# Eight-core decoder layers: scores from the transposed tiles and a query-key product in place of keys

### Which function is being tuned?

```python
x = x + layernorm(attn0(layernorm(x)))       # a block-masked 512x512 product
x = x + layernorm(ffn0(layernorm(x)))        # silu(gate + b) * (up + b), 1376 wide, then down + b
x = x + layernorm(attn1(layernorm(x)))
x = x + layernorm(ffn1(layernorm(x)))        # quantized, for the core's own 128 tokens
...
qkv = x @ Wqkv + bqkv                        # x is 512 tokens x 512, Wqkv is 512 x 384
q, k, v = split(qkv, 3)                      # 128 features each, one head
attn = softmax(q @ k.T / sqrt(128))
out = attn @ v @ Wo + bo
```

### What does the change do?

The keys are no longer computed. The query of tile 0 is projected in its transposed form (128 columns), multiplied by the transposed key weights (12 matmuls of 128 columns), split, and multiplied by the transposed tiles (24 matmuls of 256 columns), on top of a bias product (6 of 256). Each tile's v is a product of its own of 128 columns, with two matmuls that add the bias of v ahead of it; v of tiles 1 to 3 comes behind the scores. The key weights are loaded once more and transposed on TensorE in the first feed-forward together with the bias of v (6 transposes), between units 12 and 13. To free two banks for that, units 12 and 13 put gate and up into halves of one bank, and their silu waits for both. The cast of the last layer's tile `NI + 7` on ScalarE moves from ahead of the exponential to behind the cast of the last two v tiles.

```diff
+PACKED = LAST_A - 1, LAST_A
...
+        def bv_bank(part):
+            return ring[:, 3, part * P:(part + 1) * P]
+        def unit_bank(u, a):
+            if u in PACKED:
+                return ring[:, u - PACKED[0], 2 * a * P:2 * (a + 1) * P]
+            return ring[:, 2 * (u % 2) + a, toks(*UNITS[u][1:])]
...
+        def q_bank():
+            return ring[:, 3, 0:P]
         def values(h):
...
+            return ring[:, 2 * h, 0:2 * P]
         def score_bank(h):
...
+            return ring[:, 2 * h + 1]
...
+            sp.dma_start(wk_full[:].rearrange("p (k m) -> p k m", k=KC),
+                         w_qkv.rearrange("p (k a m) -> p k a m", k=KC, a=3)[:, :, 1]).then_inc(wk_loaded, 16)
...
+            pool.wait_ge(wkT_hi_ready, 1)
+            G.tensor_tensor(wkT_all(wide_lo), wk_full[:].rearrange("p (k m) -> p k m", k=KC),
+                            f32(wkT_all(wide_hi)), ALU.subtract).then_inc(wkT_lo_ready, 1)
+            pool.wait_ge(wkT_lo_ready, 1)
             pool.wait_ge(gate_lo_ready, EARLY)
             set_bias_row(NU - 1)
-            for t0, t1 in HALVES:
-                for name in ("ffn0", "in2"):
-                    root(name, t0)
-                    root(name, t1 - 1)
+            root("ffn0", 0)
+            root("ffn0", 1)
+            root("in2", 0)
+            root("in2", 1)
+            root("ffn0", 2)
+            root("ffn0", 3)
+            pool.wait_ge(q_hi_ready, 1)
+            pool.wait_ge(q_full_ready, 1)
+            G.tensor_tensor(qT_lo[:], q_full, f32(qT_hi[:]), ALU.subtract).then_inc(q_lo_ready, 1)
+            root("in2", 2)
+            root("in2", 3)
...
+                if u in PACKED:
+                    act.wait_ge(up_ready, u + 1)
+                S.activation(sil[par][:, t0 // 2:t1 // 2], by_half(unit_bank(u, 0)), ACT.Silu, bias=bg[:, i:i + 1]).then_inc(silu_done, 1)
...
+                if u == LAST_A - 1:
+                    act.wait_ge(wk_transposed, 1)
+                    S.copy(wk_full[:], wkT_bank()).then_inc(wkT_copied, 1)
+                    act.wait_ge(wkT_copied, 1)
+                    act.wait_ge(attw_lo_ready, KC)
+                    S.copy(wkT_all(wide_hi), wk_full[:].rearrange("p (k m) -> p k m", k=KC)).then_inc(wkT_hi_ready, 1)
...
+            def v_high(h):
+                act.wait_ge(v_prod, HALVES[h][1])
+                S.copy(v_hi[:, toks(*HALVES[h])], values(h)).then_inc(v_hi_ready, 1)
+            act.wait_ge(q_prod, 1)
+            act.wait_ge(wkT_lo_ready, 1)
+            S.activation(qT_hi[:], q_bank(), ACT.Identity, bias=bqk[:, 0:1]).then_inc(q_hi_ready, 1)
+            S.activation(q_full, q_bank(), ACT.Identity, bias=bqk[:, 0:1]).then_inc(q_full_ready, 1)
             xT_high(T_IN2, 1, acc[:, 1])
-            S.activation(act_scratch[:], minus_half[:], ACT.Exp)
-            def qk_copy(t):
-                act.wait_ge(qkv_prod, t + 1)
-                S.copy(y[:, 0, toks(2 * t, t + 2)], ring[:, t, t * P:2 * P]).then_inc(qk_copied, 1)
-            def k_high(h):
-                if h == 0:
-                    act.wait_ge(qk_transposed, 1)
-                else:
-                    act.wait_ge(k1_prod, 1)
-                S.activation(kT_hi[:, toks(*HALVES[h])], kT(h), ACT.Identity, bias=bqk[:, 1:2]).then_inc(k_hi_ready, 1)
...
-            qk_copy(0)
+            act.wait_ge(acc_ready, A_FFN0 + TT)
+            S.copy(bo_hi, bo[:]).then_inc(bo_hi_ready, 1)
+            act.wait_ge(qk_prod, 1)
+            S.copy(qk_hi, acc[:, 0]).then_inc(qk_hi_ready, 1)
             norm_in("in2", 2, T_IN2)
             xT_high(T_IN2, 2, acc[:, 2])
-            qk_copy(1)
             xT_high(T_IN2, 3, acc[:, 3])
-            k_high(0)
-            S.activation(qT_hi[:], qk_T(0)[:, 0:P], ACT.Identity, bias=bqk[:, 0:1]).then_inc(q_hi_ready, 1)
+            S.activation(act_scratch[:], minus_half[:], ACT.Exp)
             v_high(0)
-            act.wait_ge(bo_ready, 1)
-            S.copy(bo_hi, bo[:]).then_inc(bo_hi_ready, 1)
-            k_high(1)
-            gu_high(NI + 7)
...
             v_high(1)
+            gu_high(NI + 7)
...
+                    dve.wait_ge(wk_transposed, 1)
+                    V.tensor_copy(bv_hi[:], bv_bank(0)).then_inc(bv_row_ready, 1)
+                    V.tensor_copy(bv_lo[:], bv_bank(1)).then_inc(bv_row_ready, 1)
...
-            dve.wait_ge(bv_prod, 1)
-            V.tensor_tensor(bo[:], bo[:], ring[:, 3], ALU.add).then_inc(bo_ready, 1)
-            def k_low(h):
...
-                dve.wait_ge(k_hi_ready, h + 1)
-                V.scalar_tensor_tensor(out=kT_lo[:, c], in0=kT(h), scalar=bqk[:, 1:2], in1=f32(kT_hi[:, c]),
-                                       op0=ALU.add, op1=ALU.subtract).then_inc(k_lo_ready, 1)
+            dve.wait_ge(qk_hi_ready, 1)
+            V.tensor_tensor(qk_lo, acc[:, 0], f32(qk_hi), ALU.subtract).then_inc(qk_lo_ready, 1)
...
             def score_max(h):
                 dve.wait_ge(scored, h + 1)
                 V.reduce_max(row_max[:, h:h + 1], score_bank(h)[:, 0:2 * P], AX).then_inc(maxed, 1)
             xT_low(T_IN2, 2, acc[:, 2])
...
             xT_low(T_IN2, 3, acc[:, 3])
-            dve.wait_ge(q_hi_ready, 1)
-            k_low(0)
-            V.scalar_tensor_tensor(out=qT_lo[:], in0=qk_T(0)[:, 0:P], scalar=bqk[:, 0:1], in1=f32(qT_hi[:]),
-                                   op0=ALU.add, op1=ALU.subtract).then_inc(q_lo_ready, 1)
-            v_low(0)
...
-            k_low(1)
             score_max(0)
             score_max(1)
...
+            v_low(0)
...
             dve.wait_ge(bo_hi_ready, 1)
             V.tensor_tensor(bo_lo, bo[:], f32(bo_hi), ALU.subtract).then_inc(bo_lo_ready, 1)
             dve.wait_ge(exp_done, 2)
...
+                    if u - 1 in PACKED[1:]:
+                        pe.wait_ge(prod_ready, u - 1 + a)
+                    matmuls_late(unit_bank(u, a),
...
+            def transpose_attention_weights():
+                pe.wait_ge(wk_loaded, 16)
+                pe.wait_ge(bv_lo_ready, 1)
+                for part, cols in enumerate((bv_hi, bv_lo)):
+                    nc.tensor.transpose(bv_bank(part), f32(cols[:]), ident[:])
+                for k in range(KC):
+                    ins = nc.tensor.transpose(wkT_bank()[:, tok(k)], wk_full[:, tok(k)], ident[:])
+                ins.then_inc(wk_transposed, 1)
...
+                    transpose_attention_weights()
+            pe.wait_ge(wkT_copied, 1)
+            pe.wait_ge(bv_row_ready, 2)
...
-            transpose_tile(T_IN2, 1, acc[:, 1])
-            def qkv(t, a, before_low=lambda: None):
-                def wait_low():
-                    before_low()
-                    pe.wait_ge(xT_lo_ready, T_IN2 + t + 1)
-                pe.wait_ge(xT_hi_ready, T_IN2 + t + 1)
-                matmuls_late(ring[:, t, a * P:3 * P],
-                             [(xT(k, tok(t)), (wqkv(wide_hi, k, a), wqkv(wide_lo, k, a))) for k in range(KC)],
-                             0, wait_low).then_inc(qkv_prod, 1)
-            def transpose_qk(tiles):
-                for q in tiles:
-                    pe.wait_ge(qk_copied, max(q, 1))
-                    ins = nc.tensor.transpose(qk_T(0)[:, tok(q)], y[:, 0, tok(q)], ident[:])
+            def own_query():
+                pe.wait_ge(xT_hi_ready, T_IN2 + 1)
+                matmuls_late(q_bank(), [((wq(wide_hi, k), wq(wide_lo, k)), xT(k, tok(0))) for k in range(KC)],
+                             1, lambda: pe.wait_ge(xT_lo_ready, T_IN2 + 1)).then_inc(q_prod, 1)
+            def value(t):
+                dst = values(t // 2)[:, tok(t % 2)]
+                for row in (bv_hi, bv_lo):
+                    nc.tensor.matmul(dst, mean_row[:], row[:], start=row is bv_hi, stop=False)
+                wait_xT(T_IN2, t + 1)
+                matmuls(dst, [(xT(k, tok(t)), (wv(wide_hi, k), wv(wide_lo, k))) for k in range(KC)],
+                        start=False).then_inc(v_prod, 1)
+            def key_query():
+                pe.wait_ge(q_hi_ready, 1)
+                for k in range(KC):
+                    ins = matmuls_late(acc[:, 0, tok(k)], [((wkT(wide_hi, k), wkT(wide_lo, k)), (qT_hi[:], qT_lo[:]))],
+                                       1, lambda: pe.wait_ge(q_lo_ready, 1))
+                ins.then_inc(qk_prod, 1)
+            def score_bias(h):
+                matmuls(score_bank(h)[:, 0:2 * P], [((qT_hi[:], qT_lo[:]), (bk_hi[:], bk_lo[:]))], stop=False)
+            def score_part(h, q_part, x_part, stop=False):
+                for k in range(KC):
+                    ins = nc.tensor.matmul(score_bank(h)[:, 0:2 * P], q_part[:, tok(k)], x_part[:, k, toks(*HALVES[h])],
+                                           start=False, stop=stop and k == KC - 1)
                 return ins
-            def key_1():
-                pe.wait_ge(xT_hi_ready, T_IN2 + TT)
-                pe.wait_ge(xT_lo_ready, T_IN2 + 3)
-                matmuls_late(kT(1), [((wk(wide_hi, k), wk(wide_lo, k)), xT(k, toks(*HALVES[1]))) for k in range(KC)],
```

(169 more changed lines are left out.)

3 lines of the change are left out of this document (removed).

### What did one profiled run look like?

One profiled execution on the slowest core, in us unless ns is written; L12 is line 12 of the kernel. 1 busy time (PEld: TensorE's weight loads), 2 busy tenths in 40 slices (PEclk: granted clock), 3 DMA queues, 4 the chain that ended last, 5 costly groups with the idle time before them and its releaser, 6 DMA issues.

```text
span 172.6 us, 3027 instructions; the slowest of 8 cores (170.2 to 172.6 us)
## 1 busy us (share of the span) xinstructions
PE 162.1 (94%) x1099; PEld 143.8 (83%) x1099; DVE 120.3 (70%) x224; ACT 88.6 (51%) x156; POOL 62.9 (36%) x67
## 2 busy tenths in 40 slices
PE   7949999999999999999999999999999999999950
PEld 7949877899999888888888989999799897888940
DVE  1456878784977566377978764757799878986544
ACT  4604456555855735275582545423586795563520
POOL 2009039881344459153743441542221542000001
PEclk9996999999999999999999999999999999999996
DMA  5897885445075500699997555450000000100001
GB/s 163 103 338 254 254 227 168 127 155 122 4 225 202 182 4 0 238 270 312 269 330 203 201 187 182 125 172 12 0 4 2 0 6 0 61 0 0 4 0 61
DMA packets 9519, 22.30 MB, mean 129 GB/s; under 512 B 1568, under 2 KB 1952, under 8 KB 9504
## 3 DMA queue, kind: packets, MB, share of 16 engines
q1 hardware_dynamic: 9360, 22.04, 42.0%
q10 hardware_dynamic: 144, 0.07, 0.1%
HBM read 21.84 MB, written 0.26 MB: 128 GB/s over the span
## 4 chain that ended last, share of the span: by engine, by line
PE 71%; issue 14%; DMA 5%; DVE 5%; ACT 2%; SPq 1%; POOLq 0%; POOL 0%; DVEq 0%
PE ring L1179 13%; PE ring L1178 13%; PE ring L1182 13%; PE acc L1170 6%; PE acc L1171 6%; PE acc L1172 6%; DMA raw_gu<-mask_dram 5%; PE ring L1195 4%; PE acc L1234 2%; PE acc L1217 2%; PE acc L1189 2%; DVE stats L775 1%; PE acc L1224 1%; ACT y L602 1%; PE acc L1182 1%
## 5 line engine op out<-in xcount | busy, mean ns | idle before, releaser
L445 POOL TENSOR_TENSOR wgu_lo<-raw_gu,wgu_hi 128x512 fp32r<-128x512 f32 x18 | 29.3, 1632 | 37.3 <-ACT wgu_hi L551 37.3
L1178 PE MATMUL ring<-xT_hi,wgu_hi 128*128 128x256 f32 (+1 forms) x120 | 35.6, 318 | 0.0
L1179 PE MATMUL ring<-xT_hi,wgu_lo 128*128 128x256 f32 (+1 forms) x120 | 35.6, 318 | 0.0
L439 POOL TENSOR_TENSOR rstd<-mv,minus_half 128x1 f32<-128x1 f32 x19 | 10.8, 567 | 47.9 <-DVE mv L778 47.9
L1178 PEld LDWEIGHTS ring<-xT_hi,wgu_hi 128*128 128x128 f32 x120 | 22.8, 190 | 2.3 <-ACT xT_hi L545 0.4
L1179 PEld LDWEIGHTS ring<-xT_hi,wgu_lo 128*128 128x128 f32 x120 | 22.8, 190 | 1.8
L580 ACT CAST g_hi<-y 128x256 fp32r<-128x256 f32 (+2 forms) x17 | 8.0, 470 | 30.7 <-DVE y L931 30.7
L1182 PE MATMUL ring<-xT_lo,wgu_hi 128*128 128x256 f32 (+1 forms) x120 | 23.5, 318 | 0.0
L551 ACT CAST wgu_hi<-raw_gu 128x1024 fp32r<-128x1024 f32 x20 | 20.8, 1047 | 3.4 <-DMA raw_gu<-ffn_gu_dram 3.4
L861 DVE TENSOR_TENSOR wd_lo<-raw_d,wd_hi 128x512 fp32r<-128x512 f32 x16 | 21.8, 1370 | 0.0
L841 DVE TENSOR_TENSOR wgu_lo<-raw_gu,wgu_hi 128x512 fp32r<-128x512 f32 x17 | 16.0, 941 | 8.3 <-ACT wgu_hi L551 8.3
(11 more groups left out here) (210 smaller groups left out, 337.0 us busy)
## 6 DMA issues: line engine op xcount, KB each, us to landing
raw_gu<-ffn_gu_dram SPq DMA_DIRECT2D x22, 512.0 KB, 5.7
raw_d<-ffn_d_dram SPq DMA_DIRECT2D x22, 256.0 KB, 5.8
x<-x_in_dram SPq DMA_DIRECT2D x4, 256.0 KB, 5.0
raw_gu<-mask_dram SPq DMA_DIRECT2D x4, 256.0 KB, 8.4
raw_gu<-w_mix_dram SPq DMA_DIRECT2D x4, 256.0 KB, 8.2
raw_gu<-w_qkv_dram SPq DMA_DIRECT2D x1, 768.0 KB, 4.9
bo<-b_o_dram SPq DMA_DIRECT2D x1, 256.0 KB, 2.9
raw_gu<-w_o_dram SPq DMA_DIRECT2D x1, 256.0 KB, 5.3
```

What stands on the lines that cost most here:

```text
L445: G.tensor_tensor(lo[:, 0].rearrange("p k m -> p (k m)"), raw_gu[:, r, 0:KC * P], f32(hi[:, 0].rearrange("p k m -> p (k m)")), ALU.subtrac ...
L1178: nc.tensor.matmul(dst, w[0], m[0], start=start and q == 0, stop=False)
L1179: nc.tensor.matmul(dst, w[late], m[1 - late], start=False, stop=False)
```

### How long did it take before?

| | before |
|---|---|
| median of 3 runs | 173.68 us |
| the profiled execution's own time | 174.42 us |
| span of its slowest core | 172.6 us |
| TensorE busy over the span | 94% |
| TensorE, 89.00 to 123.60 us (end of the first feed-forward) | 34.60 of 34.60 us |
| TensorE, 123.60 to 137.76 us (attention up to the transposed probabilities) | 13.85 of 14.16 us |
| VectorE / ScalarE / GpSimd there | 12.90 / 10.31 / 4.39 us |
| VectorE, 89.00 to 123.60 us | 23.48 of 34.60 us |
| chain that ended last, by engine | PE 71%, issue 14%, DMA 5%, DVE 5%, ACT 2% |

### What happened to the run time?

The kernel now needs 2.7% more time.

The changed kernel took 178.11 us (median of 5 runs, 177.65 to 179.23) against 173.68 us: a ratio of 1.0266 with a 95% interval of 1.0229 to 1.0304. By this ratio it takes 4.6 us more (4.0 to 5.3); the two medians are 4.4 us apart. It is slower.

A forecast was written before the change was run, and what follows sets the result against it. TensorE was taken as the bound of the attention stage. A norm 3.9 us late plus 0.7 us for six transposes made 4.6 us, 178.3 us, a little less with better overlap: 178.0 us, range 176.2 to 179.4.

The forecast's parts named there:

- 42 v matmuls: Between scores and transposes of the probabilities: 4.6 us where 12 filled 1.3 us, so the transposes come 2.6 us late.
- Narrow matmuls: Attention stage on TensorE: 0.18 us at 384 columns, still 0.11 us at 128, so cutting the fused projections saves little per matmul.
- a net 3 us more of TensorE work: Attention stage: -2.2 us for 384 columns, +6.2 for 128, over -0.5 for 512, -0.3 for transposes.
- The scores did end earlier: End of the scores: near 134.9 us instead of 135.5, as the query no longer waits for the second tile.
- wait for a copy of v: Exponential in the attention stage: waits for a value copy behind the second value tile, hidden by the 42 value matmuls.
- second chain: Ahead of the attention norm: late weight cast delays GpSimd's and VectorE's low parts; norm near 145.2 us, 3.9 us late.
- The six transposes: First feed-forward, where TensorE is never idle: six more transposes add 0.7 us.
- the packing costs nothing: First feed-forward: two units in shared banks delay their silu, but VectorE has slack, so nothing is added.
- The term for the attention stage: Attention stage up to its norm: the norm starts 3.9 us late, and nothing later gives this back.

### Why was the prediction right?

The prediction was 178.0 us, slower, and 178.11 us was measured, against 173.68 us before. The main cause is that the change puts more and narrower matmuls on TensorE, the engine without slack in the attention stage: the stretch from the first feed-forward to the transposes of the probabilities grew by 2.80 us, and with 24 of the 42 v matmuls behind the scores left out (the low products for three of the four tiles), the transposes started 2.68 us earlier and the kernel took 175.48 us. Two smaller causes add to it: a moved weight cast (1.60 us) and six added transposes (0.66 us).

- **Narrow matmuls cost nearly what wide ones do.** The forecast took 0.18 us for 384 columns, 0.12 for 256 and 0.11 for 128 from the chain of the kernel before and counted a net 3 us more of TensorE work. TensorE's busy time in this stretch rose from 11.29 to 14.16 us, 2.87 us. What grew is the number of matmuls and not that of the columns: 56 more products of 128 columns against 12 of 384, 3 of 512 and 3 transposes fewer are 38 matmuls more, but only 640 columns more, as many as in five narrow matmuls. The fused projection of q, k and v gave 384 columns for 0.18 us; one third of it alone costs 0.11. No run put wide products back into the changed kernel, so the part of the width rests on these paces. The Trainium skill, page "TensorE: Matmul & The Clock Gate", section "LDWEIGHTS (loading the stationary operand)", puts the time in ns of loading the stationary operand at its number of columns over 1.2; the estimate from that is 107 ns for 128 columns. The trace agrees: weight and matmul pairs of 128 columns follow each other at 0.11 us at a granted clock of 1.00.

- **The scores did end earlier, and it did not help.** The forecast had them end 0.6 us earlier. Measured from VectorE's reading of the last `ffn0` accumulator, the last row maximum began after 9.93 us instead of 10.15 us: 0.22 us. This step was sized wrongly. It counted on the query no longer waiting for the second tile, but in the kernel before TensorE was busy for 10.02 of the 10.13 us up to the end of the scores, so there was next to no wait to save. What stood behind the scores mattered more: 42 v matmuls (4.6 us) where 12 had filled the time of maximum and exponential. The exponential ended at 137.7 us and the transposes began at 139.39 us. Its wait for a copy of v, which the forecast also named, was hidden by that, as forecast. TensorE had only 0.28 us without work in this stretch before and has 0.20 us now, so its length is that of the work; whether v ahead of the scores would do better was not run.

- **A moved cast made a second chain.** The forecast said that the last-layer weight cast, now behind the last v tile, would pull two GpSimd subtractions and one on VectorE in front of the attention norm, for 1.3 us on top. Measured: 1.60 us. That this came so near is partly luck, as two lengths were wrong in opposite directions. The forecast took 1.28 and 1.73 us for the two GpSimd subtractions and 1.23 us for VectorE's; they took 1.29, 1.33 and 1.69 us. The 1.73 and the 1.23 us came from rows of the kernel before in which the two engines held each other (last section). With only that cast moved back into an idle gap of ScalarE, the norm came 1.69 us earlier, and the stretch from the transposes to the norm was 4.19 us, against 4.29 us before the change. The part that the forecast did not name is a 0.86 us wait of TensorE: the copies of the transposed probabilities stand behind the same cast on ScalarE.

- **The six transposes cost 0.66 us; the forecast said 0.7.** TensorE is busy for all of the first feed-forward (35.00 of 35.00 us), so each transpose is added. Without the transposes and the copies of their results, and with the two units still packed into shared banks, that stage had exactly its old length. The forecast that the packing costs nothing held: VectorE (23.91 us busy) and ScalarE (15.09 us) had enough slack for the later silu.

- **The sum.** Forecast were 3.9 us for the attention stage up to its norm and 0.7 us for the transposes ahead of it, 4.6 us; measured from the first unit on, 4.40 + 0.66 = 5.06 us. The term for the attention stage was 0.5 us too small: 0.2 us up to the transposes (2.6 against 2.80) and 0.3 us behind them (1.3 against 1.60). The forecast also gave the clock time of the norm, 145.2 us, and the trace has 145.28 us, which is luck: in the trace of the changed kernel that core's first unit began 1.01 us earlier than in the trace before (30.89 instead of 31.90 us), nearly as much as the missing 0.5 us and the 0.66 us of the transposes together. That 178.0 us lies within 0.1 us of the measured 178.11 us is luck of the same kind: the medians are 4.4 us apart, less than the 5.06 us of the traces, and the start of the work, which differs from run to run by more than that, is in the medians.

With the low v products, the late cast and the six transposes all left out at once the kernel took 174.07 us, a ratio of 1.0031 (0.9992 to 1.007) to the kernel before, and the norm started 109.44 us after the first unit, against 109.35 us. So the three terms add up to the loss. The rest of the change is not free for that, since the kernel before computes the low v products too: the 24 score matmuls from the transposed tiles take about 2.9 us (24 at their pace of 0.12 us) in place of matmuls that went. What shows is a balance, in which the new form needs 38 matmuls more. The relief for the other engines was small and bought nothing: VectorE's busy time in the stretch fell by 1.09 us, of which 0.55 us was one subtraction that GpSimd had held, and ScalarE's fell only by the cast that moved. Neither set the length of the stretch.

### What carries over to other kernels?

Before splitting a fused product, read the pace of its matmuls at both widths from the chain: where 128 columns cost 0.11 us and 384 cost 0.18 us, the fused one does the work of three narrow ones for the price of less than two, and an algebraic rewrite that saves work on other engines can still lengthen the stage. What matters of a new order is also what then stands behind the last dependency: 12 matmuls hid beside the softmax's maximum and exponential, 42 did not. When a cast is moved on an in-order engine, follow all who wait for it and for what stands behind it; put it where that engine is idle for longer than the cast takes.

### What did the runs show of the hardware beyond that?

In these traces a VectorE subtraction with all operands in SBUF is held by a GpSimd one beside it. VectorE's 128x512 subtraction of the last-layer weights took 1.69 us while GpSimd's own ran from 143.53 to 144.81 us, and 0.69 us with nothing beside it. In the kernel before it took 1.23 us, starting at 140.10, beside a GpSimd instruction from 139.49 to 140.79 us; in both cases it ended 0.54 to 0.55 us after GpSimd's, so the 1.23 us that the forecast took for its own length was partly such a wait too. The kernel before shows the same once more a little earlier, and there GpSimd is held in turn: its next instruction took 1.73 us, where the same one took 1.33 us after the change.

```profile
136.14 1.24 DVE L1052 TENSOR_TENSOR g_lo<-bo,g_hi 128x512 fp32r<-128x512 f32 x1
140.10 1.23 DVE L841 TENSOR_TENSOR wgu_lo<-raw_gu,wgu_hi 128x512 fp32r<-128x512 f32 x1
```

```profile
135.56 1.27 POOL L445 TENSOR_TENSOR wgu_lo<-raw_gu,wgu_hi 128x512 fp32r<-128x512 f32 x1 [5.52 <-ACT wgu_hi L551]
136.79 1.73 POOL L455 TENSOR_TENSOR wgu_lo<-raw_gu,wgu_hi 128x512 fp32r<-128x512 f32 x1
139.49 1.30 POOL L445 TENSOR_TENSOR wgu_lo<-raw_gu,wgu_hi 128x512 fp32r<-128x512 f32 x1 [0.97 <-ACT wgu_hi L551]
```

VectorE's subtractions that read one operand from PSUM were not lengthened: those of the probabilities took 0.42 us in the midst of GpSimd's work, and 0.41 to 0.43 us with none beside them, in the run with the weight cast moved early. The Trainium skill, page "SBUF — State Buffer", section "Who interferes with whom", says that a VectorE instruction with two inputs in SBUF contends with a GpSimd instruction that reads SBUF, and one with at most one such input, outside the two-port modes, does not; the traces agree. Moving the GpSimd instruction away from one victim only gave it another: 0.92 us won ahead of the norm and 0.83 us lost behind it, where two residual additions took 1.72 us instead of 0.88.

On five of the 56 cores in the seven traces the granted clock of TensorE fell to the lower of its two levels (1.2 GHz) for a time ahead of the first unit. In the trace of the kernel before core 3 is one of them; its mean granted clock from 10 to 16 us was 0.72, after TensorE had sat idle for 2.23 us:

```profile
10.00:16.00 6.00, 4.71 (x52) 4.75 (x53) 4.08 (x8) 1.26 (x3) 3.15 (x4) 0.72 0.89 285
```

These five began the first unit at 31.5 to 31.9 us and each was the slowest or next to slowest core of its run, while the other 51, at a granted clock of 1.00 up to there, began it at 28.0 to 30.9 us. None of the eight cores of the changed kernel's trace is among them. With the three causes left out, the five runs with such a core (mean granted clock of about 0.98) have a median of 174.25 us and the other five one of 172.91 us.

The start of the work moves a lot from core to core and run to run (28.0 to 31.9 us for the first unit), while the stretch from there to the attention norm repeats to within 0.05 us on all 8 cores. Terms of half a microsecond can be read from such a stretch, but not from the medians of four or five times.
